# Windowed attention with post-norm FFN on eight cores: attention weights transposed by DMA instead of by TensorE

## The chip, the cores and the metric

The kernel runs on the 8 cores of one Trainium2 chip. Each core takes 2048 of the 16384 tokens and works alone: nothing is exchanged between cores. The metric is the device time in microseconds of the slowest core. Engines are named as in the profile: PE (TensorE), DVE (VectorE), ACT (ScalarE), POOL (GpSimd), SP (SyncE). Each has an instruction queue that it works through in order.

## The reference

One layer: attention in windows of 256 tokens, 16 heads of 64 with one shared key and value head, then a gated FFN, each with a residual and a LayerNorm behind it.

```python
q = x @ q_w.T                       # 16 heads of 64
k, v = split(x @ kv_w.T)            # one head, shared
attn = softmax(qb @ kb.T * SCALE)   # per window of 256 and head
out  = attn @ vb                    # then @ proj_w.T + proj_b
x = _layernorm(x + out)
h = _silu(x @ wg.T) * (x @ wu.T)    # hidden 3072, int8 weights * 1/127
x = _layernorm(x + h @ wd.T)
```

## The kernel before, in words

The program is written once as a list of operations with the tiles that each reads and writes; from these a small class (`Prog`) derives the semaphore waits. Each engine gets its own operations in the order in which they are emitted, so the order of emission is the order on every queue. Operations tagged `sd` are DMAs on SP's queue, those tagged `gd` DMAs on POOL's.

The 2048 tokens are four chunks of 512. The **prologue** loads x and the weights, computes K and V (`emit_KV`) and Q (`emit_Q`) for all four chunks, and runs the attention of chunk 0 between these. Then, for each chunk c, the 24 **gate/up** pieces run (`emit_GU`, 16 matmuls each), with the attention of chunk c+1 between them, then the **down** matmuls, six pieces of 8 matmuls for each 128 tokens, with the output projection of chunk c+1 (`emit_proj`) between them. The last chunk has no attention beside it.

A **unit** of attention is one pair of heads (j) in one window (w); a chunk has 16. `Attn.slot` emits one slot, in which four units are at different steps: scores S of unit k (`emit_S`, four matmuls, `ps<-krep,qo`), AV of unit k-3 (`emit_AV`, four matmuls, `ps<-at,vt`), max and exp of unit k (`emit_max_exp`), the division by the sum ("norm") of unit k-1 (`emit_norm`, `eb<-eb,rr`), and the transposition of unit k-2 (`emit_AT`), which comes first in the slot. Slots are placed by a fixed pace: after every 1.55 pieces in the prologue, after every 1.5 beside gate/up and down, and so by turns after one piece and after two. In the prologue the scores of successive units use two pairs of PSUM banks by turns; beside gate/up there is one pair, so that S of a unit waits for the exp of the unit before it. The weights tile `eb` has three buffers, the transposed tile `at` two.

`emit_AT` is what the change touches. For AV the weights must lie with the key positions on the partitions, so a unit's 128 x 1024 weights are turned in eight blocks of 128 x 128: PE multiplies each by an identity matrix (L390) into one PSUM bank, and DVE copies the result into `at` (L397).

`prefetch_x0` loads 128 tokens of the residual x (512 KB, `rb<-xtm`) on SP's queue, and POOL adds the projection's bias (L500). For chunk 0 three of these are emitted in `more_loads`, behind the big weight loads, and wait for the second half of the projection weights. POOL's order puts the three bias additions ahead of the small operations of the first LayerNorm (L478, L480). The normed tokens (`x2s`) are turned by PE for the FFN (L531, "x2T"). SP's queue carries, beside these loads, only the stores of the result (`y<-rb`). The gate/up weights are loaded on POOL's queue, three pieces ahead, in four buffers.

Of the kernel before, what the change touches and what calls it, by code (L numbers as in the profile page):

```python
# [8 lines left out]
BF16 = mybir.dt.bfloat16  # L9
# [12 lines left out]
WIN = 256  # L22
# [6 lines left out]
NRB = 3  # L29
# [109 lines left out]
def build_program():  # L139
# [12 lines left out]
    P = Prog()  # L152

    with ExitStack() as ctx:
        sb = lambda name, shape, dt: ctx.enter_context(nc.sbuf_tensor(name, shape, dt))
# [13 lines left out]
        junk_sb = sb("junk", [128, DM], BF16)  # L169
        tb_sb = sb("tb", [128, NTB, CT], F32)  # L170
        e_sb = sb("eb", [128, NE, 4, WIN], BF16)
        at_sb = sb("at", [128, 2, 4, WIN], BF16)
        identB = sb("identB", [128, 128], BF16)
        identB2 = sb("identB2", [128, 64], BF16)
        cpool = sb("cpool", [128, 8], F32)
# [17 lines left out]
        def bank(i):  # L193
            return psall[:, i, :]
# [4 lines left out]
        def bankB(i):  # L199
            return psall[:, i, :].bitcast(BF16)  # L200
# [50 lines left out]
        def mm(pairs, note, reads, writes):  # L251
            def fn(t):
                last = None
                for (o, l, r, st_, sp, tpos) in pairs:
                    last = t.matmul(o, l, r, start=st_, stop=sp,  # L255
                                    tile_position=tpos)
                return last
            return P.op("t", fn, reads=reads, writes=writes, note=note)
# [78 lines left out]
        def emit_S(u, sb0):  # L337
            j, w, i = u
            c, par = w // 2, i % 4
            pairs = []  # L340
            for wt in range(2):
                for h in range(2):
                    pairs.append((bank(sb0 + h)[:, wt * 256:(wt + 1) * 256],
                                  QO_sb[h * 64:(h + 1) * 64, j,
                                        w * 256 + wt * 128:w * 256 + (wt + 1) * 128],
                                  kr_sb[h * 64:(h + 1) * 64, w * 256:(w + 1) * 256],
                                  True, True, None))
            mm(pairs, f"S j{j} w{w}", reads=(f"Q{j}_{w}", f"krl{c}", f"krh{c}"),
               writes=(f"pb{sb0}", f"pb{sb0 + 1}"))

        def emit_max_exp(u, sb0):
            j, w, i = u
            par, ep = i % 4, i % NE
            P.op("v", lambda v: v.tensor_reduce(  # L354
                nm_sb[:, par, :],
                bank2(sb0).rearrange("p a (t u) -> p (a t) u", t=2),
                AX.X, ALU.max, negate=True),
                reads=(f"pb{sb0}", f"pb{sb0 + 1}"), writes=(f"nm{par}",),
                note=f"max j{j} w{w}")
            for x, (h, wt) in enumerate(HW):  # L360
                P.op("c", lambda s, x=x, h=h, wt=wt: s.activation(  # L361
                    e_sb[:, ep, x, :], bank(sb0 + h)[:, wt * 256:(wt + 1) * 256],
                    AF.Exp, bias=nm_sb[:, par, x:x + 1],
                    accum_out=sums_sb[:, par, x:x + 1]),
                    reads=(f"pb{sb0 + h}", f"nm{par}"),
                    writes=(f"E{ep}_{x}", f"sm{par}_{x}"), note=f"exp j{j} w{w} {x}")

        def emit_norm(u):
            j, w, i = u
            par, ep = i % 4, i % NE  # L370
            P.op("v", lambda v: v.reciprocal(rr_sb[:, par, :], sums_sb[:, par, :]),  # L371
                 reads=tuple(f"sm{par}_{x}" for x in range(4)), writes=(f"rr{par}",),
                 note="recip")
            for x in range(4):
                P.op("v", lambda v, x=x: v.tensor_scalar_mul(  # L375
                    e_sb[:, ep, x, :], e_sb[:, ep, x, :], rr_sb[:, par, x:x + 1]),
                    reads=(f"E{ep}_{x}", f"rr{par}"), writes=(f"E{ep}_{x}",),
                    note="norm")

        def emit_AT(u):  # L380
            j, w, i = u
            ep, ap_ = i % NE, i % 2

            def fn(t):
                last = None
                for h in range(2):
                    for c in range(2):
                        for wt in range(2):
                            off = h * 512 + c * 256 + wt * 128
                            last = t.transpose(  # L390
                                bankB(7)[:, off:off + 128],
                                e_sb[:, ep, 2 * h + wt, c * 128:(c + 1) * 128],
                                identB[:, :])
                return last
            P.op("t", fn, reads=tuple(f"E{ep}_{x}" for x in range(4)) + ("ident",),
                 writes=("pb7",), note=f"AT j{j} w{w}")
            P.op("v", lambda v: v.tensor_copy(  # L397
                at_sb[:, ap_, :, :],
                bankB(7)[:, 0:1024].rearrange("p (x w) -> p x w", x=4)),
                reads=("pb7",), writes=(f"AT{ap_}",), note="AT evac")  # L400

        def emit_AV(u):
            j, w, i = u
            ap_, half = i % 2, i % 2
            pairs = []
            for c in range(2):
                for h in range(2):
                    pairs.append((bank(4)[h * 64:(h + 1) * 64,
                                          half * 256:(half + 1) * 256],
                                  vt_sb[:, 2 * w + c, :],  # L410
                                  at_sb[:, ap_, 2 * h + c, :], c == 0, c == 1,
                                  (0, h * 64)))
            mm(pairs, f"AV j{j} w{w}", reads=(f"AT{ap_}", f"vt{w // 2}"),
               writes=("pb4",))
            P.op("c", lambda s: s.activation(  # L415
                QO_sb[:, j, w * 256:(w + 1) * 256],
                bank(4)[:, half * 256:(half + 1) * 256], AF.Copy),
                reads=("pb4",), writes=(f"Q{j}_{w}",), note="O evac")

        class Attn:  # L420
# [10 lines left out]
            def slot(self):  # L431
                k, U = self.k, self.units
                self.k += 1
                sb0 = self.banks[k % len(self.banks)]
                if 0 <= k - 2 < self.n:
                    emit_AT(U[k - 2])
                if k < self.n:
                    emit_S(U[k], sb0)
                if 0 <= k - 3 < self.n:
                    emit_AV(U[k - 3])  # L440
                if k < self.n:
                    emit_max_exp(U[k], sb0)
                if 0 <= k - 1 < self.n:
                    emit_norm(U[k - 1])


        pair_ctr = [0]
# [7 lines left out]
        def next_rb():  # L455
            rb_ctr[0] += 1
            return rb_ctr[0] % NRB
# [35 lines left out]
        def prefetch_x0(c, t, after=()):  # L493
            rb = next_rb()
            rb_of[(c, t)] = rb
            row0 = c * CT + t * 128
            P.dma("sd", f"rb{rb}", lambda s: s.dma_start(
                rb_sb[:, rb, :], xtm_d[row0:row0 + 128, :]),
                reads=after, writes=(f"rb{rb}",), note=f"x0 c{c}t{t}")
            P.op("g", lambda g: g.tensor_tensor(rb_sb[:, rb, :], rb_sb[:, rb, :],  # L500
                                                brep_sb[:, :], ALU.add),
                 reads=(f"rb{rb}", "brep"), writes=(f"rb{rb}",), note="x0 + b")
# [129 lines left out]
        def more_loads():  # L632
            ld_x(3, 0, 0, 8, "xa")
            for h in range(2):
                ld(f"wp{h}", wp_sb[:, 4 * h:4 * h + 4, :], wp_d[:, 4 * h:4 * h + 4, :],
                   (f"wp{h}",), "ld wp")
            ld("brep", brep_sb[:, :], brep_d[:, :], ("brep",), "ld brep")
            for gm in range(NWGU):
                ld_wgu(gm)
            for h in range(3):  # L640
                ld(f"wd{h}", wd_sb[:, 8 * h:8 * h + 8, :], wd_d[:, 8 * h:8 * h + 8, :],
                   (f"wd{h}",), "ld wd")
            for t in range(NRB):
                prefetch_x0(0, t, ("wp1",))
        att = Attn(0, (0, 2))
        dense = list(pro)
        seq = []
# [13 lines left out]
        for i, f in enumerate(head):  # L661
            f()
            tick()
            while not att.done() and i >= nxt:
                att.slot()
                nxt += per
            if att.k >= 12 and started["p"] < 2 and i >= 21:
                if started["p"] == 0:
                    wait_fence_x1()
                emit_proj(0, started["p"])  # L670
                started["p"] += 1
                tick()
        drain(att)
        while started["p"] < NTC:
            t = started["p"]
# [13 lines left out]
        for c in range(NCK):  # L689
            last = c == NCK - 1  # L690
# [91 lines left out]
```

How the kernel before makes its waits and increments, by code:

```python
            def body(eng):  # L126
                for (btag, fn, waits, sem, amt, note) in self.ops:
                    if btag not in tags:
                        continue
                    for (s, val) in waits:
                        eng.wait_ge(semh[s], val)
                    last = fn(eng)
                    assert last is not None, f"op {note} returned no instruction"
                    last.then_inc(semh[sem], amt)
# [595 lines left out]
            def sync_body(eng):  # L730
                mk(("sd",))(eng)
                for i in range(NRB):
                    eng.wait_ge(semh[f"rb{i}"], P.cnt[f"rb{i}"])
```

## Time and profile before

| | us |
|---|---|
| median of 3 runs (808.34 to 839.53) | 808.71 |
| profiled execution | 806.39 |
| its span (first to last instruction, slowest core) | 804.8 |
| busy PE / DVE / ACT / POOL, share of the span | 90% / 50% / 31% / 16% |
| PE's identity matmuls on the weights (L390), 512 | 39.3 |
| DVE's copies of the transposed weights (L397), 64 | 43.9 |

The eight cores' spans lie between 802.3 and 804.8 us, with a mean granted clock of 0.975 to 0.979. Busy time of a matmul includes its passage through the pipeline, so the cost of a matmul in PE's queue is read from the distance between starts. In the rows further down a timeline row gives the start, the time to the last end, the engine, the line and operation with the tiles it writes and reads, and, in brackets, how long the engine sat idle before it and what ended that. In the table by stretch each engine has its busy time and, in brackets, the number of its instructions; the last three columns are the granted clock, the mean busy share of the 16 DMA engines, and GB/s.

### The profile page before, as it was taken

The page shows a single profiled execution, that of the slowest core. Times are in us where ns is not written, and L with a number is a line of the kernel's source. Part 1 is how long each engine was busy: PE and PEld are TensorE (multiplying, and loading weights), DVE is VectorE, ACT ScalarE, POOL GpSimd, SP SyncE. Part 2 cuts the span into 40 slices and gives each one's busy share as a digit, 9 for nine tenths or more (in the row PEclk, how much of TensorE's full clock was granted, in tenths as well). Part 3 has the DMA queues.
Part 4 walks back from the last instruction along what each step waited for, and adds up shares of the span by engine and source line. Part 5 has one row for each costly group of instructions (what it writes and reads, how often), then busy time and mean ns, then how long its engine had stood idle before and what let it go on. Part 6 is the DMA issues. An engine that isn't in the chain of part 4 may idle for free.

```text
span 804.8 us, 11778 instructions; the slowest of 8 cores (802.3 to 804.8 us)
## 1 busy us (share of the span) xinstructions
PE 721.8 (90%) x4048; PEld 341.6 (42%) x4126; DVE 402.8 (50%) x812; ACT 250.7 (31%) x757; POOL 125.8 (16%) x207
## 2 busy tenths in 40 slices
PE   2878888999999997999999979999999979999993
PEld 2434443444444443444444434444444434444441
DVE  0367673467675332577774323777772334344221
ACT  0356442244443120444442112444441112111110
POOL 4020401011111121211120231111111121111000
PEclk9999999999999998999999998999999989999997
DMA  6979710233331121533330211533321114443011
GB/s 101 158 104 307 285 54 1 78 105 132 118 119 53 53 68 37 186 130 122 114 132 1 99 58 55 182 127 115 126 80 53 53 52 158 143 149 127 1 53 53
DMA packets 21370, 83.34 MB, mean 104 GB/s; under 512 B 2368, under 2 KB 2368, under 8 KB 20288
## 3 DMA queue, kind: packets, MB, share of 16 engines
q0 software_dynamic: 16704, 65.81, 27.7%
q1 hardware_dynamic: 4608, 16.78, 6.0%
q8 instruction: 34, 0.56, 0.3%
q14 instruction: 24, 0.20, 0.1%
HBM read 54.53 MB, written 8.39 MB: 78 GB/s over the span
## 4 chain that ended last, share of the span: by engine, by line
PE 47%; DVE 20%; ACT 12%; issue 9%; DMA 8%; POOL 3%; DVEq 0%; SPq 0%; POOLq 0%; ACTq 0%
PE ps L255 44%; ACT eb L361 8%; DVE nm L354 6%; DVE tb L561 5%; DMA rb<-xtm 5%; DVE at L397 3%; DMA wpsb<-wp 3%; DVE rb L466 2%; ACT tb L558 2%; POOL rb L500 1%; PE ps L531 1%; ACT junk L474 1%; PE ps L246 1%; PE ps L390 1%; DVE x2s L484 1%
## 5 line engine op out<-in xcount | busy, mean ns | idle before, releaser
L255 PE MATMUL ps<-xb,wgu_sb 128*128 128x512 bf16 x1496 | 336.3, 379 | 3.1 <-issue 1.4
L255 PEld LDWEIGHTS ps<-xb,wgu_sb 128*128 128x128 bf16 x1536 | 146.5, 98 | 179.7 <-issue 9.0
L255 PE MATMUL ps<-wdres,hbuf 128*128 128x512 bf16 x746 | 174.4, 386 | 1.2
L361 ACT ACTIVATE eb<-ps,nm 128x256 bf16<-128x256 f32 x256 | 118.0, 473 | 133.8 <-DVE rr L371 118.5
L561 DVE SCALAR_TENSOR_TENSOR tb<-tb,ps 128x512 f32<-128x512 f32 x96 | 65.9, 686 | 112.1 <-ACT tb L558 112.1
L255 PEld LDWEIGHTS ps<-wdres,hbuf 128*128 128x128 bf16 x768 | 74.9, 99 | 90.1 <-issue 7.3
L474 ACT ACTIVATE junk<-rb,ln 128x1024 bf16<-128x1024 f32 x32 | 36.7, 1148 | 211.3 <-DVE ln L472 211.3
L545 POOL DMA_DIRECT2D wgu_sb<-wgu x96 | 52.7, 551 | 314.0 <-PE ps L255 200.1
L354 DVE TENSOR_REDUCE nm<-ps 128x4 f32<-128x1024 f32 x64 | 77.8, 1215 | 0.0
L558 ACT ACTIVATE tb<-ps 128x512 f32<-128x512 f32 x96 | 56.1, 603 | 68.7 <-PE ps L255 68.7
L565 DVE SCALAR_TENSOR_TENSOR hbuf<-tb,ps 128x512 bf16<-128x512 f32 x96 | 66.0, 688 | 18.0 <-PE ps L255 10.2
L375 DVE TENSOR_SCALAR eb<-eb,rr 128x256 bf16<-128x256 bf16 x256 | 58.4, 291 | 7.0
L466 DVE SCALAR_TENSOR_TENSOR rb<-ps,x2s 128x1024 f32<-128x1024 f32 x16 | 19.6, 1225 | 82.5 <-PE ps L255 82.5
L255 PE MATMUL ps<-wpsb,qo 128*128 128x512 bf16 x251 | 57.0, 379 | 0.3
L397 DVE COPY at<-ps 128x1024 bf16<-128x1024 bf16 x64 | 43.9, 686 | 20.0 <-PE ps L390 20.0
L415 ACT ACTIVATE qo<-ps 128x256 bf16<-128x256 f32 x64 | 24.6, 384 | 88.9 <-PE ps L255 88.7
L361 ACT ACTIVATION_READ_ACCUMULATOR eb<-ps,nm 128x1 f32 x256 | 52.0, 203 | 0.0
L390 PE MATMUL ps<-identB,eb 128*128 128x128 bf16 x512 | 39.3, 220 | 13.2 <-DVE eb L375 10.7
L255 PE MATMUL ps<-xb,hbuf 128*128 128x512 bf16 x185 | 46.1, 400 | 2.5 <-ACT qo L327 0.9
L500 POOL TENSOR_TENSOR rb<-rb,brep_sb 128x1024 f32<-128x1024 f32 x16 | 37.7, 2354 | 63.8 <-DMA rb<-xtm 59.9
L390 PEld LDWEIGHTS ps<-identB,eb 128*128 128x128 bf16 x512 | 33.0, 98 | 31.5 <-issue 20.6
L478 POOL TENSOR_SCALAR ln<-ln 128x1 f32<-128x1 f32 x32 | 6.1, 192 | 248.6 <-ACT junk L474 248.5
(51 smaller groups left out, 325.6 us busy)
## 6 DMA issues: line engine op xcount, KB each, us to landing
wgu_sb<-wgu POOLq DMA_DIRECT2D x96, 512.0 KB, 3.5
rb<-xtm SPq DMA_DIRECT2D x16, 512.0 KB, 4.7
y<-rb SPq DMA_DIRECT2D x16, 512.0 KB, 3.1
wdres<-wd POOLq DMA_DIRECT2D x3, 2048.0 KB, 38.9
hbuf<-wq POOLq DMA_DIRECT2D x8, 256.0 KB, 7.8
xb<-xfc POOLq DMA_DIRECT2D x2, 1024.0 KB, 14.5
wpsb<-wp POOLq DMA_DIRECT2D x2, 1024.0 KB, 20.0
xb<-xfc POOLq DMA_DIRECT2D x2, 512.0 KB, 8.7
```

Source lines behind the costliest of these rows:

```text
L255: last = t.matmul(o, l, r, start=st_, stop=sp, tile_position=tpos)
L354: P.op("v", lambda v: v.tensor_reduce(nm_sb[:, par, :], bank2(sb0).rearrange("p a (t u) -> p (a t) u", t=2), AX.X, ALU.max, negate=True), ...
L361: P.op("c", lambda s, x=x, h=h, wt=wt: s.activation(e_sb[:, ep, x, :], bank(sb0 + h)[:, wt * 256:(wt + 1) * 256], AF.Exp, bias=nm_sb[:, pa ...
L375: P.op("v", lambda v, x=x: v.tensor_scalar_mul(e_sb[:, ep, x, :], e_sb[:, ep, x, :], rr_sb[:, par, x:x + 1]), reads=(f"E{ep}_{x}", f"rr{pa ...
L390: last = t.transpose(bankB(7)[:, off:off + 128], e_sb[:, ep, 2 * h + wt, c * 128:(c + 1) * 128], identB[:, :])
L397: P.op("v", lambda v: v.tensor_copy(at_sb[:, ap_, :, :], bankB(7)[:, 0:1024].rearrange("p (x w) -> p x w", x=4)), reads=("pb7",), writes=( ...
L474: P.op("c", lambda s: s.activation(junk_sb[:, :], r, AF.Square, bias=st(1), accum_out=st(2)), reads=(f"rb{rb}", f"lnb{lp}"), writes=("junk ...
L500: P.op("g", lambda g: g.tensor_tensor(rb_sb[:, rb, :], rb_sb[:, rb, :], brep_sb[:, :], ALU.add), reads=(f"rb{rb}", "brep"), writes=(f"rb{r ...
L545: P.dma("gd", f"wgu{q}", lambda g: g.dma_start(wgu_sb[:, q, :, :, :], wgu_d[m, :, :, :].rearrange("p a (k f) -> p a k f", k=DC)), writes=( ...
L558: P.op("c", lambda s: s.activation(tb_sb[:, tb, :], bank(pb)[:, 0:CT], AF.Tanh, scale=0.5 * FS), reads=(f"pb{pb}",), writes=(f"tb{tb}",), ...
L561: P.op("v", lambda v: v.scalar_tensor_tensor(tb_sb[:, tb, :], tb_sb[:, tb, :], 1.0, bank(pb)[:, 0:CT], ALU.add, ALU.mult), reads=(f"pb{pb} ...
L565: P.op("v", lambda v: v.scalar_tensor_tensor(H_v[:, m, :], tb_sb[:, tb, :], 0.5 * FS * FS, bank(pb + 1)[:, 0:CT], ALU.mult, ALU.mult), rea ...
```

## The change

`emit_AT` no longer uses PE, PSUM or DVE. It issues one transposing DMA per unit on SP's queue, from the weights tile into `at`, whose layout is now eight blocks of 128 (so `emit_AV` picks every second block). It is emitted one slot earlier, behind the norm of the same unit; AV stays where it was. The three residual loads of chunk 0, with their bias additions, are emitted after the twentieth item of the prologue and no longer in `more_loads`.

```diff
-        at_sb = sb("at", [128, 2, 4, WIN], BF16)
+        at_sb = sb("at", [128, 2, 8, 128], BF16)
...
         def emit_AT(u):
             j, w, i = u
             ep, ap_ = i % NE, i % 2
-
-            def fn(t):
-                last = None
-                for h in range(2):
-                    for c in range(2):
-                        for wt in range(2):
-                            off = h * 512 + c * 256 + wt * 128
-                            last = t.transpose(
-                                bankB(7)[:, off:off + 128],
-                                e_sb[:, ep, 2 * h + wt, c * 128:(c + 1) * 128],
-                                identB[:, :])
-                return last
-            P.op("t", fn, reads=tuple(f"E{ep}_{x}" for x in range(4)) + ("ident",),
-                 writes=("pb7",), note=f"AT j{j} w{w}")
-            P.op("v", lambda v: v.tensor_copy(
+            P.dma("sd", f"at{ap_}", lambda s: s.dma_start_transpose(
                 at_sb[:, ap_, :, :],
-                bankB(7)[:, 0:1024].rearrange("p (x w) -> p x w", x=4)),
-                reads=("pb7",), writes=(f"AT{ap_}",), note="AT evac")
+                e_sb[:, ep, :, :].rearrange("p x w -> p (x w)")),
+                reads=tuple(f"E{ep}_{x}" for x in range(4)),
+                writes=(f"AT{ap_}",), note=f"AT j{j} w{w}")
...
-                                  at_sb[:, ap_, 2 * h + c, :], c == 0, c == 1,
+                                  at_sb[:, ap_, 4 * h + c:4 * h + 4:2, :],
+                                  c == 0, c == 1,
...
-                if 0 <= k - 2 < self.n:
-                    emit_AT(U[k - 2])
...
                 if 0 <= k - 1 < self.n:
                     emit_norm(U[k - 1])
+                    emit_AT(U[k - 1])
...
-            for t in range(NRB):
-                prefetch_x0(0, t, ("wp1",))
...
+            if i == 19:
+                for t in range(NRB):
+                    prefetch_x0(0, t, ("wp1",))
```

On PE's queue in the gate/up stage of the first chunk, before, a slot stood between gate/up pieces (`ps<-xb,wgu_sb`) like this:

```order
L390 MATMUL ps<-identB,eb 128x128 [waits sem_v]
L390 MATMUL ps<-identB,eb 128x128 x7
L255 MATMUL ps<-krep,qo 128x256 [waits sem_c]
L255 MATMUL ps<-krep,qo 128x256 x3
L255 MATMUL ps<-at,vt 64x256 x4
L255 MATMUL ps<-xb,wgu_sb 128x512 [waits sem_wgu3]
```

The same slot there now, on PE's queue:

```order
L255 MATMUL ps<-krep,qo 128x256 [waits sem_c]
L255 MATMUL ps<-krep,qo 128x256 x3
L255 MATMUL ps<-at,vt 64x256 [waits sem_at1]
L255 MATMUL ps<-at,vt 64x256 x3
L255 MATMUL ps<-xb,wgu_sb 128x512 [waits sem_wgu3]
```

The eight identity matmuls with their wait for DVE are gone, and AV now waits for the semaphore of a DMA (`sem_at0` or `sem_at1`), which it did not before.

SP's queue from its start, before (`rb<-xtm` is a residual load, `y<-rb` a store):

```order
L497 DMA rb<-xtm 128x1024 [waits sem_wp1]
L497 DMA rb<-xtm 128x1024 x2
L497 DMA rb<-xtm 128x1024 [waits sem_c,sem_v] x2
L604 DMA y<-rb 128x1024 [waits sem_v]
```

SP's queue from its start through the first 32 transposes, now:

```order
L383 DMA_TRANSPOSE at<-eb 128x8x128 x10
L484 DMA rb<-xtm 128x1024 x3
L383 DMA_TRANSPOSE at<-eb 128x8x128 x6
L484 DMA rb<-xtm 128x1024
L383 DMA_TRANSPOSE at<-eb 128x8x128 x15
L484 DMA rb<-xtm 128x1024
L383 DMA_TRANSPOSE at<-eb 128x8x128
L591 DMA y<-rb 128x1024
```

The three first residual loads stand behind ten transposes, and in each later chunk one residual load stands between the fifteenth transpose and the sixteenth. Each transpose waits on SP for DVE's norm and, from the third on, for the AV that last read the same `at` buffer.

## Rows read from the trace of the kernel before

**Rows 1.** Costliest groups of instructions, whole span (page, part 5).

```profile
L397 DVE COPY at<-ps 128x1024 bf16<-128x1024 bf16 x64 | 43.9, 686 | 20.0 <-PE ps L390 20.0
...
L390 PE MATMUL ps<-identB,eb 128*128 128x128 bf16 x512 | 39.3, 220 | 13.2 <-DVE eb L375 10.7
```

**Rows 2.** Busy time by stretch: window, its length, engines, clock, DMA share.

```profile
48.00:92.00 44.00, 36.50 (x246) 17.22 (x250) 32.37 (x72) 24.76 (x88) 8.88 (x11) 0.96 1.03 292
...
160.00:240.00 80.00, 77.72 (x475) 37.03 (x482) 57.23 (x124) 37.40 (x130) 9.54 (x18) 1.00 0.36 124
```

**Rows 3.** Timeline of PE, gate/up stage: start, us, instructions, idle before.

```profile
187.48 0.61 PE L390 MATMUL ps<-identB,eb 128*128 128x128 bf16 x8
188.28 0.39 PE L255 MATMUL ps<-krep,qo 64*128 64x256 bf16 x4 [0.19 <-ACT eb L361]
...
195.86 0.61 PE L390 MATMUL ps<-identB,eb 128*128 128x128 bf16 x8
196.40 0.39 PE L255 MATMUL ps<-krep,qo 64*128 64x256 bf16 x4
196.73 0.41 PE L255 MATMUL ps<-at,vt 128*64 128x256 bf16 x4
```

**Rows 4.** Timeline of DVE, same stretch.

```profile
184.89 1.22 DVE L354 TENSOR_REDUCE nm<-ps 128x4 f32<-128x1024 f32 x1
...
192.13 0.87 DVE L375 TENSOR_SCALAR eb<-eb,rr 128x256 bf16<-128x256 bf16 x4
...
197.94 1.22 DVE L354 TENSOR_REDUCE nm<-ps 128x4 f32<-128x1024 f32 x1
```

**Rows 5.** DMA issues of SP's queue: count, KB each, median us to landing.

```profile
rb<-xtm SPq DMA_DIRECT2D x16, 512.0 KB, 4.7
y<-rb SPq DMA_DIRECT2D x16, 512.0 KB, 3.1
```

**Rows 6.** Timeline of PE, prologue.

```profile
34.58 0.39 PE L255 MATMUL ps<-krep,qo 64*128 64x256 bf16 x4
...
76.76 0.39 PE L255 MATMUL ps<-krep,qo 64*128 64x256 bf16 x4
...
87.30 0.39 PE L255 MATMUL ps<-krep,qo 64*128 64x256 bf16 x4
...
100.27 0.61 PE L531 MATMUL ps<-identB,x2s 128*128 128x128 bf16 x8 [1.77 <-DVE x2s L484]
101.82 0.96 PE L390 MATMUL ps<-identB,eb 128*128 128x128 bf16 x8 [0.94 <-DVE xb L537]
...
146.69 3.62 PE L255 MATMUL ps<-xb,wgu_sb 128*128 128x512 bf16 x16
```

**Rows 7.** Timeline of DVE, prologue.

```profile
79.11 0.87 DVE L375 TENSOR_SCALAR eb<-eb,rr 128x256 bf16<-128x256 bf16 x4
```

**Rows 8.** Timeline of SP's queue, to the second load.

```profile
70.35 1.00 SPq L497 DMA_DIRECT2D rb<-xtm  x2
```

**Rows 9.** Timeline of POOL, prologue.

```profile
83.59 2.36 POOL L500 TENSOR_TENSOR rb<-rb,brep_sb 128x1024 f32<-128x1024 f32 x1 [31.29 <-DMA rb<-xtm]
...
95.77 2.35 POOL L500 TENSOR_TENSOR rb<-rb,brep_sb 128x1024 f32<-128x1024 f32 x1 [3.59 <-ACT qo L327]
```

**Rows 10.** Tile rb, 60 to 110 us: loads from issue to landing.

```profile
DMA to landing us min/median/max: 3.9/13.1/24.2
```

**Rows 11.** Timeline of PE, end of the second chunk's attention.

```profile
248.97 0.39 PE L255 MATMUL ps<-krep,qo 64*128 64x256 bf16 x4
...
253.22 0.61 PE L390 MATMUL ps<-identB,eb 128*128 128x128 bf16 x8 [1.68 <-DVE eb L375]
...
260.27 0.41 PE L255 MATMUL ps<-at,vt 128*64 128x256 bf16 x4
```

**Rows 12.** Timeline of DVE, same stretch.

```profile
252.20 0.88 DVE L375 TENSOR_SCALAR eb<-eb,rr 128x256 bf16<-128x256 bf16 x4
...
254.81 0.87 DVE L375 TENSOR_SCALAR eb<-eb,rr 128x256 bf16<-128x256 bf16 x4
```

## The prediction

> **What bounds the kernel now.** I read the page's engine shares first, then the windows of two stages, then the timelines at the three places that the change touches. TensorE (PE) is busy nearly all the time where attention runs beside the gate/up matmuls: 77.7 of 80 us [rows 2]. There every instruction taken off PE's queue is time, as long as nothing new makes PE wait. In the prologue PE is busy 36.5 of 44 us, and all 16 DMA engines are full (share 1.03, against 0.36 in gate/up) [rows 2]. Time there hangs on loads.
>
> **What is removed.** Each of the 64 units loses eight identity matmuls and a VectorE (DVE) copy. In gate/up the eight start at 195.86 and the scores S after them at 196.40: 0.54 us of PE's queue [rows 3]. The group's total says 39.3 us for 512, and 13.2 us more of waits ahead of them [rows 1], most of these outside gate/up. The page "TensorE: Matmul & The Clock Gate" of the Trainium skill, Part 4, gives about 275 ns for a 128x128 transpose in a kernel. By that one unit would be worth 2.2 us and the forecast would be 721; the 0.54 us between the two rows contradict it, and I go by the rows. The copy is 0.69 us, 43.9 us in all [rows 1]. DVE is not full (57 of 80 us [rows 2]), so I cost its removal at nothing by itself. It does start the next max earlier, which matters for S: in every second slot S already waits 0.19 us for the exp before it [rows 3], since gate/up units have a single pair of score banks.
>
> **What is added.** Per unit there is one transposing DMA of 256 KB on SyncE's (SP's) queue. It waits for the unit's norm, and the AV matmuls, two slots later in PE's in-order queue, wait for its landing. Behind a late AV stand the next gate/up matmuls. ScalarE's O evacuation waits for AV, and the next exps stand behind it.
>
> No transposing DMA is in this trace. The nearest rows are the same queue's plain transfers of 512 KB: stores 3.1 us, loads 4.7 us [rows 5], and up to 24.2 us when the engines are full [rows 10]. I take 4.7 us in quiet stages: same queue, twice the bytes, which leaves room for a costlier kind of transfer. For the full stretch I take half of the first prologue load, issued at 70.35 and used at 83.59 [rows 8, 9]: 13.2 / 2 = 6.6 us. The ends, 3.1 and 24.2, go into the range.
>
> How long may it take in gate/up? S starts at 188.28, and the norm emitted in its slot ends at 192.13 + 0.87 = 193.00, 4.7 us later [rows 3, 4]. AV starts 0.33 us after its slot's S [rows 3]. Slots come in pairs, 184.89 to 197.94, a mean of 6.53 us [rows 4]; without the transposes 5.99. So a transpose has 2 x 5.99 - 4.7 + 0.33 = 7.6 us. At 4.7 it is hidden. Other transfers are not hurt, I think: DMA share is 0.36 there [rows 2].
>
> **Gate/up.** In three chunks, 14 of 16 units each run inside the full PE queue: 3 x 14 x 0.54 = **-22.7 us**.
>
> **The end of each chunk's attention.** The last two units have little work behind them. Before, from the last S (248.97) to the last AV (260.27) it took 11.3 us, with a wait of 1.68 us for the norm [rows 11]. Now, S comes at 248.43 (its predecessor's transpose is gone). The copy gone, norm 14 ends near 252.5, against 252.20 + 0.88 [rows 12], and its transpose lands at 257.2. PE gets to that AV after S, AV and three down pieces at 254.6 and waits 2.6 us. Unit 15's norm ends near 254.4 (before: 254.81 + 0.87 [rows 12]); its transpose stands behind a 512 KB residual load on the queue and lands between 259.1 and 262.5. The last AV, due at 259.3, starts at about 260.5. That is 12.1 us against 11.3: **+0.8 each, +2.3 in three** (-0.4 to +2.8 each).
>
> **Prologue.** From the second S (34.58) to the thirteenth (87.30) there are 11 steps of 4.79 us [rows 6]. The tenth unit's norm ends at 79.11 + 0.87, 3.2 us after the S at 76.76 [rows 6, 7], so a transpose has 2 x 4.79 - 3.2 + 0.33 = 6.7 us at the old pace. At 6.6 us the old pace just holds: PE gives up its gain there to the transposes' landing. The residual loads now stand behind ten transposes on SP: they start near 80 instead of 70.35. The third was used at 95.77 [rows 9], and the second LN step's small operations on POOL stand behind that. Landing lies between 92 (if transposes are quick, the pace gains and the loads get through as the full stretch ends, at about 92 [rows 2]) and 105.4 (the same 25.4 us after issue); I take 102, 6 us later. This moves the x2 transpose at 100.27 [rows 6]. After it, five more transposes (2.7 us) and the waits ahead of them (0.94 [rows 6] and about as much again) go, 4 us. **+2 us** up to the first gate/up matmul at 146.69 [rows 6], with -8 and +6 as ends.
>
> **Sum**, against the profiled execution of 806.4 us: -22.7 + 2.3 + 2 = -18.4, or 788.0. The median of the runs shown is 2.3 us higher, so I expect **790 us**. With the ends of the terms this case reaches from 777 to 800.
>
> **Rivals.**
> (a) The prologue loses more. Three 512 KB loads now sit ahead of transposes 10 and 11 on one queue; with all DMA engines full, the third load lands at 105 and AV 10 a few us after it, PE idles and its clock falls. After the 1.77 and 0.94 us of idle at 100 the eight transposes already took 0.96 us instead of 0.61 [rows 6]. A further 12 us: 802. For it speaks the share of 1.03; against it, that the load backlog ends near 92.
> (b) S takes the place of the transposes. If max can't start earlier (DVE held by the gate operations), S waits 0.54 us longer for exp in every second slot: 21 x 0.54 = 11.3 us back, 802. Against it: the copy ran directly ahead of max.
> (c) Slower: transposing moves bytes far more slowly than copying does, and PE waits for it in every unit. Beyond 7.6 us in gate/up the pace is (4.4 + L) / 2, where L is issue to landing. At L = 10.4, halfway between 7.6 and the median of loads under load, 13.1 [rows 10]: gate/up 7.40 against 6.53 over 45 steps, +39; prologue (2.9 + 10.4) / 2 = 6.65 against 4.79 over 11 steps, +20; the three ends 0.8 + 5.7 each, +20. Together +79: 888 us. It decides from L = 8.4 (826 us); at 13.1 it gives 972. Against it: quiet transfers of twice the size land in 3.1 to 4.7 us; for it: no row shows a transfer of this kind. On its side is the page "VectorE: DVE Perf Modes" of the Trainium skill, "The three transpose paths": 1309 ns for a 128x128 block by DMA against 390 ns on TensorE. Eight blocks end to end would be an estimated 10.5 us, and the time 889; no run so far shows it.
> That the change does something else than it says is no case: no identity matmul on these tiles is left on PE, and SP issues 64 transposes.
>
> **Chances.** Forecast 0.52, (a) 0.13, (b) 0.07, (c) 0.28. A measurement of this kernel tells 2% from no change, 792.5 to 824.9. Of the forecast 0.38 lies below 792.5 and 0.14 above. (a) gives 0.11 within and 0.02 slower, (b) 0.07 within, (c) 0.02 within and 0.26 slower. Faster 0.38, within 2% 0.34, slower 0.28. The range: 778 leaves out about 0.03 below; up to 870 it takes in (c) as far as L = 9.8, leaving about 0.16 above.
>
> **What would show it.** Right: DVE without the copy at L397; transposes in gate/up landing in under 7.6 us; pairs of max there 12 us apart instead of 13.05; PE waiting 2 to 3 us for a DMA twice per chunk end; first gate/up matmul near 149. Wrong: PE waiting for the transposes in the middle of gate/up; pairs of max that stay near 13 with longer waits of S for exp; x2T in the prologue after 108; weight loads landing so late that gate/up waits for them.

## The result

The changed kernel takes 811.0 us against 808.5 us (medians of 20 runs each, ratio 1.0028, 95% interval 1.0015 to 1.0041). The ratio is that of the fast runs: one run of each kernel, 839.5 us before and 879.2 us now, was in a slower state with a lower granted clock on one die and is left out of it. The forecast was 790 us, range 778 to 870, with a gain of over 2% as the likeliest outcome. The time lies in the range, but on the other side of no change.

A large change that moves the time by 2.5 us is a balance of two things here. The first piece of gate/up and the chunk boundaries on PE's timeline show both. They are taken on the slowest core of each profiled execution, in us; the spans of these two are 804.8 and 811.2 us, 6.4 apart and not 2.5. "Ends" is from the first down piece to the first projection.

| stretch | before | after | difference | predicted |
|---|---|---|---|---|
| prologue, up to the first gate/up matmul | 146.7 | 177.4 | +30.7 | +2 |
| gate/up, chunk 1 / 2 / 3 | 102.9 / 103.5 / 103.5 | 95.5 / 96.1 / 96.2 | -7.4 / -7.4 / -7.3 | -7.6 each |
| ends, chunk 1 / 2 / 3 | 14.5 / 14.2 / 14.2 | 15.3 / 13.6 / 13.3 | +0.8 / -0.6 / -0.9 | +0.8 each |
| rest of the span | 305.4 | 303.9 | -1.5 | 0 |

Gate/up gave what was forecast. The prologue took it all back on the slowest core. On the others it lost less: the first gate/up matmul came at 165.6 to 177.4 us on the eight cores, against 144.4 to 147.8 before. Their spans, 802.3 to 804.8 us before, now lie between 797.3 and 811.2, and four cores end earlier than any did before. The time of the kernel is that of the slowest; why the cores differ stays open.

### The profile page after: what moved, and what is told of

Read it like the earlier page. It is cut to its first block, busy times and chain, and to the rows that moved or that the text cites. A ratio compares the mean times of both kernels' runs of the same rounds, so it can differ in the third digit from the quotient of the medians.

```text
span 811.2 us, 10954 instructions; the slowest of 8 cores (797.3 to 811.2 us)
## 1 busy us (share of the span) xinstructions
PE 699.5 (86%) x3614; PEld 309.0 (38%) x3614; DVE 365.5 (45%) x748; ACT 250.5 (31%) x757; POOL 125.4 (15%) x207
## 4 chain that ended last, share of the span: by engine, by line
PE 64%; DVE 10%; DMA 10%; ACT 6%; issue 6%; POOL 2%; DVEq 0%; POOLq 0%; SPq 0%; ACTq 0%
PE ps L255 62%; DMA at<-eb 9%; ACT eb L361 4%; DVE nm L354 3%; DVE rb L453 2%; DMA rb<-xtm 2%; PE ps L518 1%; ACT junk L461 1%; DVE tb L548 1%; POOL rb L487 1%; DVE eb L375 1%; PE ps L246 1%; DVE x2s L471 1%; ACT tb L545 0%; POOL ln L467 0%
## 5 line engine op out<-in xcount | busy, mean ns | idle before, releaser
L255 PE MATMUL ps<-xb,wgu_sb 128*128 128x512 bf16 x1536 | 340.0, 379 | 0.0
L255 PE MATMUL ps<-at,vt 128*64 128x256 bf16 x256 | 26.9, 290 | 48.1 <-DMA at<-eb 48.0
L375 DVE TENSOR_SCALAR eb<-eb,rr 128x256 bf16<-128x256 bf16 x256 | 60.2, 299 | 6.8
L255 PE MATMUL ps<-xb,hbuf 128*128 128x512 bf16 x192 | 51.5, 424 | 1.3 <-ACT qo L327 1.3
L453 DVE SCALAR_TENSOR_TENSOR rb<-ps,rb 128x1024 f32<-128x1024 f32 x16 | 19.6, 1222 | 46.7 <-POOL rb L487 26.7
L255 PEld LDWEIGHTS ps<-wpsb,qo 128*128 128x128 bf16 x256 | 24.9, 98 | 32.8 <-issue 3.0
## 6 DMA issues: line engine op xcount, KB each, us to landing
wdres<-wd POOLq DMA_DIRECT2D x3, 2048.0 KB, 37.2
xb<-xfc POOLq DMA_DIRECT2D x2, 1024.0 KB, 15.3
```

The lines of the kernel that those rows point to most:

```text
L255: last = t.matmul(o, l, r, start=st_, stop=sp, tile_position=tpos)
L375: P.op("v", lambda v, x=x: v.tensor_scalar_mul(e_sb[:, ep, x, :], e_sb[:, ep, x, :], rr_sb[:, par, x:x + 1]), reads=(f"E{ep}_{x}", f"rr{pa ...
L453: P.op("v", lambda v: v.scalar_tensor_tensor(r.rearrange("p (a w) -> p a w", a=2), bank2(pb), scale, in1.rearrange("p (a w) -> p a w", a=2 ...
```

## The profile after

Two lines of the page carry it. The first is the group of AV matmuls (line, engine, tiles, count, busy us, mean ns, then idle time of PE just before them); the second, part 3 of the page, is the queue of the DMAs that SP issues: packets, MB, share of the 16 engines.

```profile
L255 PE MATMUL ps<-at,vt 128*64 128x256 bf16 x256 | 26.9, 290 | 48.1 <-DMA at<-eb 48.0
q1 hardware_dynamic: 72192, 33.56, 17.5%
```

PE now waits 48.0 us for transposes. SP's queue carried 4608 packets for the 32 loads and stores before; the 64 transposes have added 67584, so 1056 each, for 256 KB. That fits 1024 packets of 256 bytes and 32 small ones per transpose.

Where PE waits, from its timeline in the prologue:

```profile
47.01 0.63 PE L255 MATMUL ps<-at,vt 128*64 128x256 bf16 x4 [5.11 <-DMA at<-eb]
...
83.73 0.64 PE L255 MATMUL ps<-at,vt 128*64 128x256 bf16 x4 [24.26 <-DMA at<-eb]
84.30 3.60 PE L255 MATMUL ps<-xb,hbuf 128*128 128x512 bf16 x8
...
99.35 0.64 PE L255 MATMUL ps<-at,vt 128*64 128x256 bf16 x4 [11.06 <-DMA at<-eb]
99.92 6.16 PE L255 MATMUL ps<-xb,hbuf 128*128 128x512 bf16 x16
...
136.42 0.61 PE L518 MATMUL ps<-identB,x2s 128*128 128x128 bf16 x8 [0.79 <-DVE x2s L471]
...
177.37 3.62 PE L255 MATMUL ps<-xb,wgu_sb 128*128 128x512 bf16 x16
```

These three waits make 40.4 of the 48.0 us; they answer to the even pace of the S rows before [rows 6]. The x2 transpose comes at 136.4 instead of 100.3. PE was idle for nearly all of the stretch from 60 to 84 us, and its granted clock fell to a mean of 0.59 there, close to the lower level of 1.2 GHz (before, the stretch 48 to 92 had 0.96 [rows 2]); the last numbers of the row are clock, DMA share and GB/s.

```profile
60.00:84.00 24.00, 0.27 (x4) 0.22 (x4) 2.03 (x6) 0.08 (x1) 0.00 (x0) 0.59 1.06 241
```

The matmuls right behind the three long waits ran slower for it: the eight that start at 84.30 took 3.53 us up to the next start at a granted clock of 0.50, where eight such matmuls at 39.68 took 1.83 us at 1.00. Behind the three waits together this is some 5.7 us of the prologue's loss, by the distances of starts.

The transposes themselves, from issue to landing (lines of the view of tile `at`): first for 55 to 100 us, where the prologue's loads run, then for 190 to 270, in gate/up.

```profile
DMA to landing us min/median/max: 15.5/29.5/40.4
```

```profile
DMA to landing us min/median/max: 3.0/4.5/6.5
```

In gate/up they land in under 7.6 us, as forecast, and the max operations on DVE show the gain: against 13.05 us for a pair of slots before [rows 4], the pair from 213.15 to 225.06 takes 11.91.

```profile
213.15 1.22 DVE L354 TENSOR_REDUCE nm<-ps 128x4 f32<-128x1024 f32 x1
...
218.37 1.22 DVE L354 TENSOR_REDUCE nm<-ps 128x4 f32<-128x1024 f32 x1
...
225.06 1.22 DVE L354 TENSOR_REDUCE nm<-ps 128x4 f32<-128x1024 f32 x1
```

What the DMA engines did between 55 and 100 us stands in the view of the queues. q0 carries POOL's loads, q1 the transposes.

```profile
q0 software_dynamic: 1556, 11.83, 92.1%
q1 hardware_dynamic: 3168, 0.79, 11.3%
```

In 45 us 16 engines have 720 us of engine time. A load packet had 0.921 x 720 / 1556 = 0.43 us of it, at 7.6 KB; a transpose packet 26 ns, at 0.25 KB. About two transpose packets went through for each load packet. That gave the theory (P): the engines serve the two queues by turns of a few packets, and a transpose of over a thousand small packets, a mean of 66 on each of 16 engines, pays for a big load packet at each turn. Rival B: anything that SP issues is starved while POOL's loads are queued, whatever its packets. Rival C: the transposing path is slow under load. (B and C are rivals of this theory, not the prediction's rivals (b) and (c).) The experiments test them.

## The experiments

**TensorE in the prologue, DMA elsewhere.** Is the prologue the only place of the loss? The old path came back for chunk 0 (with blocks in the new layout; `by_pe` is true for chunk 0), and the residual loads went back to `more_loads`.

```diff
+                if 0 <= k - 2 < self.n and self.by_pe(k - 2):
+                    emit_AT_pe(U[k - 2])
...
-                    emit_AT(U[k - 1])
+                    if not self.by_pe(k - 1):
+                        emit_AT(U[k - 1])
```

> Chunk 0's units are transposed by TensorE again, with the residual loads where they were; chunks 1 to 3 keep the DMA transposes. Theory P (the whole loss lies in the prologue: the DMA engines serve the queues packet by packet, a unit's transpose is some 1000 packets of 256 bytes, and while the big loads run each few of them wait for a load packet of 8 to 16 KB): first gate/up matmul back near 147 us, gate/up 7.4 us shorter per chunk, ends 1 us longer: 808.5 - 3 x 6.4 = 789 us. If part of the loss came from elsewhere (the changed layout, weight loads slowed in gate/up): above 797.

Measured: 785.6 us, ratio 0.9716 (0.9691 to 0.9740). The first gate/up matmul came at 141.5 to 146.9 on the eight cores (144.4 to 147.8 before, 165.6 to 177.4 with the change), and PE's waits for transposes fell to 5.1 us:

```profile
L255 PE MATMUL ps<-at,vt 128*64 128x256 bf16 x256 | 26.4, 286 | 5.1 <-DMA at<-eb 5.1
```

With the old prologue the loss is gone, so the prologue is its place, and the gain in gate/up stays (94.9 to 96.5 us per chunk on the slowest core). The run puts back the residual loads together with the transposes and can't part the two; the next run keeps the loads late. The time is 3.4 us better than expected.

**Plain copies, rows of 2 KB.**

```diff
-            P.dma("sd", f"at{ap_}", lambda s: s.dma_start_transpose(
-                at_sb[:, ap_, :, :],
+            P.dma("sd", f"at{ap_}", lambda s: s.dma_start(
+                at_sb[:, ap_, :, :].rearrange("p x w -> p (x w)"),
```

> The changed kernel with plain copies in place of the transposes, same tiles, queue, waits and bytes, rows of 2 KB; so nothing is transposed and the output is not the reference's. Theory P: 128 packets a unit instead of 1024, so a copy under load waits for about 8 load packets per engine, 6 to 9 us; first gate/up matmul near 150, 780 to 790 us. Rival B (whatever SP issues is starved by bytes while POOL's loads are queued): as the changed kernel, first gate/up matmul at 165 to 177, 811. Rival C (the transposing path itself slows down under load): near 785, as P.

**Plain copies, runs of 256 bytes.** The same with the destination's blocks 132 wide instead of 128, so that no two runs join. In neither kernel of plain copies does `at` hold transposed weights; only their times are of use.

```diff
-        at_sb = sb("at", [128, 2, 8, 128], BF16)
+        at_sb = sb("at", [128, 2, 8, 132], BF16)
...
+            P.dma("sd", f"at{ap_}", lambda s: s.dma_start(
+                at_sb[:, ap_, :, 0:128],
+                e_sb[:, ep, :, :].rearrange("p x (c w) -> p (x c) w", c=2)),
```

> Plain copies again, but in runs of 256 bytes (the destination's blocks are padded), so as many packets as the transposes have and no transposing; the output is not the reference's. Theory P: as the changed kernel, waits of 20 to 40 us under load, first gate/up matmul at 165 to 177, 805 to 813 us. Rival B: the same. Rival C: near 785, as with 2 KB rows.

Measured: 789.7 us (two runs; ratio 0.9778, 0.9754 to 0.9803) with rows of 2 KB, 806.1 us (0.9979, 0.9966 to 0.9993) with 256 bytes. The first gate/up matmul came at 157.1 us on the slowest core with 2 KB, not near 150, and at 174.1 with 256 bytes. Landing times between 55 and 100 us, first with 2 KB:

```profile
DMA to landing us min/median/max: 4.2/11.9/14.6
```

with 256 bytes:

```profile
DMA to landing us min/median/max: 2.9/16.0/39.9
```

and PE's timeline with 256 bytes, where it waits almost as long as with the transposes (23.42 against 24.26, 11.28 against 11.06):

```profile
82.76 0.64 PE L255 MATMUL ps<-at,vt 128*64 128x256 bf16 x4 [23.42 <-DMA at<-eb]
...
98.75 0.64 PE L255 MATMUL ps<-at,vt 128*64 128x256 bf16 x4 [11.28 <-DMA at<-eb]
```

Same queue, same bytes, no transposing in either: what differs is the number of packets, and with it their size (144 and 1040 a copy on SP's queue, 1056 a transpose). B falls, and C falls as the account of the long waits. Two things are left over. The 2 KB copies were slower than I had put them, 11.9 us and not 6 to 9, and PE still waited 20.3 us for copies in all, against 42.7 and 48.0: fewer packets bring back some 20 of the 31 us, not all. And 256-byte copies are not quite the transposes: of the 6.6 us between the two spans on the slowest cores, 804.6 and 811.2, 4.2 lie at the chunk ends and 3.2 in the prologue, with 0.8 back elsewhere.

**Loads in small packets.** The other side of the turns: x of chunk 3, projection and down weights in rows of 2 KB.

```diff
-                ld(f"wd{h}", wd_sb[:, 8 * h:8 * h + 8, :], wd_d[:, 8 * h:8 * h + 8, :],
-                   (f"wd{h}",), "ld wd")
+                ld_rows(f"wd{h}", [(wd_sb[:, k:k + 1, :], wd_d[:, k:k + 1, :])
+                                   for k in range(8 * h, 8 * h + 8)],
+                        (f"wd{h}",), "ld wd")
```

> The changed kernel with the prologue's second group of loads (x of chunk 3, projection and down weights) split into DMAs with rows of 2 KB in SBUF instead of 8 and 16 KB; bytes and order are the same. Theory P: a transpose's turns come 4 to 8 times as often; at 4 of its packets per turn and 0.2 us per load packet it needs 3 us and its latency, 6 to 8 us; PE's waits for transposes in the prologue fall from 41 us to under 10, first gate/up matmul near 150, 785 to 792 us. Rivals B and C: bytes and transposes are as before, so waits near 40 us remain, 811.

Measured: 804.8 us (0.9964, 0.9952 to 0.9977), first gate/up matmul at 161.9 to 167.2. PE's four long waits for transposes in the prologue were 5.1, 14.8, 6.2 and 6.0 us, 32 in all and not under 10. The direction is P's, the size is not: the waits lie nearer to the 40 us of the rivals. Queues from 55 to 100 us:

```profile
q0 software_dynamic: 5286, 10.95, 97.0%
q1 hardware_dynamic: 4245, 1.05, 18.8%
```

```profile
DMA to landing us min/median/max: 11.3/15.8/25.8
```

A load packet now takes 0.970 x 720 / 5286 = 0.13 us, a third of 0.43; the median landing fell only from 29.5 to 15.8 us. Between the load packets 0.8 of a transpose's packets went through, not two and not the four I had assumed. How many packets make a turn is thus not a constant, and what sets it stays open. That packets decide is shown by the two kinds of copies; turns as the reason are not shown.

**The same split loads in the kernel before**, as a control:

> Control for the run with loads in small packets: the kernel before with the same split loads. Its transposes don't use the DMA engines, so if the split helped there through the transposes alone, this is no faster than the kernel before: 806 to 812 us (POOL spends 13 us more on issuing, at a time when nothing waits for it). If the split itself makes the loads cheaper: under 803.

Measured: 811.6 us (1.0032, 1.0015 to 1.0048). The split alone is no gain, as expected, so what it gave the changed kernel came through the transposes.

**Down weights late.** Without 6 of the 11.5 MB, does the held-up stretch end sooner?

```diff
         drain(att)
+        for h in range(3):
+            ld(f"wd{h}", wd_sb[:, 8 * h:8 * h + 8, :], wd_d[:, 8 * h:8 * h + 8, :],
+               (f"wd{h}",), "ld wd")
         while started["p"] < NTC:
```

> The changed kernel with the three loads of the down weights (6 of the 11.5 MB queued behind the prologue's start) moved behind chunk 0's attention. Theory P: the stretch in which transposes are held up ends near 75 us instead of 99, so PE's waits for them fall from 41 to about 25 us, first gate/up matmul near 160 on the slowest core, 795 to 802 us; the late loads may cost a few us at the start of gate/up. If the loads are not what holds the transposes up: 811, waits of 40 us.

Measured: 812.8 us (1.0039, 1.0020 to 1.0059), a miss of mine that says more than a hit. The lines are emitted behind chunk 0's attention, but POOL had nothing else to wait for and issued them at 120.86, with the last four transposes of the chunk still to come:

```profile
120.86 1.71 POOL L223 DMA_DIRECT2D wdres<-wd  x3
```

```profile
82.97 0.64 PE L255 MATMUL ps<-at,vt 128*64 128x256 bf16 x4 [22.98 <-DMA at<-eb]
...
140.06 0.64 PE L255 MATMUL ps<-at,vt 128*64 128x256 bf16 x4 [12.94 <-DMA at<-eb]
```

The wait of 11 us at 99 is gone, and one of 12.94 us stands at 140, right behind the moved loads. Transposes issued between the two groups of loads (85 to 120 us) landed in 3.0 to 3.5 us, the two issued next to the moved loads in 15.1 and 17.1. The wait follows the loads. The first long wait stayed, 22.98 us: it ended at 83, not near 75 as expected.

**The kernel before with the down weights in the middle of its prologue**, the control for two runs:

> Control: the kernel before with the same three loads moved to the middle of the prologue, behind the bias additions. The residual loads find free engines and land some 10 us sooner, so PE waits 2 to 4 us less at its first x2 transposes; the gate/up weights of piece 4 and on come behind the late loads. All theories: 803 to 810 us, so the gain of the run before this one is not the moved loads' own.

Measured: 811.1 us (1.0038, 1.0022 to 1.0053). Moving these loads is no gain but a loss of 2.7 us, just outside the expectation; its first gate/up matmul came at 146.1 to 151.1. So the prologue of the kernel before did not hang on these 6 MB of loads.

**DMA where it is quiet.** From the first experiment on: units 10 to 15 of chunk 0 by DMA too, the last unit of every chunk on TensorE (`by_pe`: `n == 15 or (self.c == 0 and n < 10)`).

> By DMA only where the engines are quiet and PE does not wait: TensorE transposes units 0 to 9 of chunk 0 and the last unit of every chunk. Against the run with all of chunk 0 on TensorE (785.6 us): six units of the late prologue give 0.54 us each and their waits, some 4 us; the last unit no longer waits 3 us behind a residual load, 2 to 2.5 us per chunk end. 774 to 779 us. If the chunk ends are bound by something else: 781 to 783.

Measured: **777.6 us**, ratio 0.9618 (0.9599 to 0.9636), the best version. PE waits for no transpose any more; what is left before AV is a wait for ACT:

```profile
L255 PE MATMUL ps<-at,vt 128*64 128x256 bf16 x256 | 26.7, 289 | 1.9 <-ACT eb L361 1.9
```

From the first down piece to the first projection the three chunk ends take 12.2, 13.4 and 12.2 us, against 14.0, 13.6 and 13.1 with all last units by DMA (each on the slowest core): 2.9 us in all, less than the 6 to 7.5 expected. The two profiled executions, 778.5 and 782.8 us, are only 4.4 us of span apart. Their slowest cores have the same prologue (146.7 and 146.9), though other cores start gate/up earlier (137.7 at the earliest, against 141.5). The 8 us between the medians are thus explained in part only.

**TensorE for all of chunk 0 and every last unit, down weights in the middle of the prologue:**

> All of chunk 0 and every last unit on TensorE, the rest by DMA, and the down weights loaded in the middle of the prologue. The gain of the chunk ends, 7 us, and what the moved loads give alone (0 to 5 us): 774 to 780 us.

Measured: 780.8 us (0.9655, 0.9635 to 0.9674), just outside the expectation. With the 2.7 us that the moved loads cost in the control, the last units on TensorE would be worth 785.6 - 780.8 + 2.7 = 7.5 us, if the two add up. The traces show less of it: the chunk ends take 36.5 us here on the slowest core, against 40.7 in the first experiment, so 4.2 us; the rest is a difference of medians that no stage accounts for.

## Why the prediction was wrong, step by step

- **Removed work, right.** 0.54 us of PE's queue per unit, from the distance of two starts [rows 3], gave -7.6 us per chunk; measured -7.3 to -7.4. That the copy ahead of max [rows 4] would make room for S to come earlier held too, so rival (b) fell.
- **Quiet landing, right, the number in part by luck.** 4.7 us taken from the loads on the same queue [rows 5], measured 4.5 in gate/up (3.0 to 6.5), inside the 7.6 us that were free. Rival (c) fell for gate/up. The stand-in was a load of twice the bytes; a plain copy of the transposes' bytes in 2 KB rows landed in 2.3 us there, and what made the transposes slower than that happened to fill the allowance. The estimate from the page "VectorE: DVE Perf Modes" of the Trainium skill, "The three transpose paths", eight blocks of 1309 ns end to end, was 10.5 us; the 4.5 us of the trace contradict that sum.
- **DMA traffic in gate/up, harmless though not small.** The share rose from 0.36 [rows 2] to 0.66, and the gate/up weights landed in 4.4 us (median of 20, 190 to 270 us) instead of 3.4 (median of 18, 160 to 240 us of the kernel before). They are loaded three pieces ahead, and PE waited for none.
- **Chunk ends, too high.** -0.6 and -0.9 us in the second and third, against +0.8 each. The +0.8 in the first is luck of one core: on five of the eight cores that end took 13.1 to 13.6 us, also less than the 14.4 to 14.5 before. PE waited for a transpose there once for long, 3.2, 1.5 and 1.4 us before the last AV, and not twice for 2 to 3.
- **The step that failed: "For the full stretch I take half of the first prologue load", 6.6 us.** It scaled a plain load's time by bytes [rows 8, 9]. Measured there: 15.5 to 40.4 us, median 29.5. The load has its 512 KB in rows of 4 KB, the transpose its 256 KB in 1024 packets of 256 bytes, and under load the packets are what is paid for, as the copies of 2 KB and 256 bytes show (at most 14.6 against 39.9 us). Halving was wrong even for a plain copy: a load of SP's queue and a 2 KB copy have 144 packets each, and the copy, of half the bytes, took a median of 11.9 us against the load's 13.2. That load was also the quickest of the three; their median between 48 and 92 us was 18.8. The upper end, 24.2 us, was too low as well, and it stands in no term: the prologue's got -8 to +6, from the residual loads alone, and the range takes in rival (c) only as far as 9.8 us. Measured: +30.7 on the slowest core, where PE's three waits (40.4 us) and the slower matmuls behind them (5.7 us) outweigh the removed work (16 x 0.54 = 8.6 us) and shorter waits elsewhere. The prediction's own sign came with it: x2T in the prologue after 108, at 136.4. That the time still lies in the range is luck: the range was wide for another reason, rival (c).
- **"Time there hangs on loads", not borne out.** Taking the 6 MB of down weights out of that stretch gained the kernel before nothing (811.1 us). The full engines mattered only once PE had to wait for a transfer there.
- **Rival (a)** named the right place with the wrong mechanism (residual loads ahead of two transposes) and 12 us. Residual loads started at 117.2, when the stretch was over, and were not what PE waited for. That its clock would fall was right.

The page "DMA: Bandwidth & Descriptors" of the Trainium skill, under "Queues, rings and completion order", says that a DMA engine goes round the queues that have work and drains a whole packet, typically some 9 to 17 descriptors, from one before it goes on. Waits that grow with the number of packets agree with going round by turns; whether a packet in the profile is such a packet or one descriptor, and so how long a turn is, no run here shows. The ratio of the profile's packets that went through, 2.0 and 0.8, is this case's own.

The warning stood in the trace of before, in its share of 1.03 for 48 to 92 us [rows 2]: with engines full, a latency cannot be had from another transfer's bytes.

## What to carry to other kernels

Before work is moved from an engine to DMA, list the stretches in which the DMA engines are full, and keep the old path there: the same transposes that gave 22 us in quiet stages cost 31 us in one loaded stretch on the slowest core, and choosing by stretch, with the last unit of every chunk on TensorE too, gave 3.8%. Price a transfer beside other traffic by its packets before its bytes. And an in-order queue that has nothing to wait for issues a "late" load at once, so where a load runs is set by what the queue waits for, not by where its line stands.

## What the runs showed of the hardware

- Beside gate/up (190 to 270 us) 256 KB from SBUF to SBUF landed in a median of 2.3 us as 2 KB rows, 3.0 us as 256-byte runs, and 4.5 us transposed. The 1.5 us between the last two are not a price of transposing by itself: with the prologue's loads over and no weight loads beside them (100 to 155 us) the ten transposes of the changed kernel landed in a median of 3.1 us, and 256-byte copies (101 to 150 us) in 2.9.
- Under the prologue's loads that difference could not be seen: PE's two longest waits were 23.4 and 11.3 us with 256-byte copies, 24.3 and 11.1 us with transposes.
- POOL's big loads were not slowed in return: the down weights landed in a median of 37.2 us beside the transposes, 38.9 us in the kernel before. Between 55 and 100 us 11.83 MB of POOL's loads went through beside transposes, 11.82 beside 2 KB copies, while SP's queue moved three times the bytes (2.49 MB, three residual loads among them, against 0.79).
- After PE's long waits the granted clock was 0.50 to 0.58 for the next 3.6 to 6.2 us of matmuls, at or near the lower of its two levels, 1.2 and 2.4 GHz: 3.53 us for eight matmuls where 1.83 us is what they take at 1.00.
